# Four first-product quarters in a row, and half of the second product between the score sets

### What is the reference?

```python
p = layer_norm(x) @ proj_w + proj_b
q, k, v, xo = split(p, 4)                      # 16 heads of 8
scores = einsum('bhlm', q, k) * decay          # causal, gamma ** (l - m)
x = x + ((scores @ v) * silu(xo)) @ reto_w + reto_b
h = layer_norm(x)
x = x + gelu(h @ ffn1_w + ffn1_b) @ ffn2_w + ffn2_b    # 128 -> 512 -> 128
```

### Which lines change?

The four quarters of the first product get a bank each (`H`), and are made in one row, ahead of the first score set. The second product is made in two calls, of two quarters of the hidden columns each: one between score sets 0 and 1, one between sets 1 and 2. It adds up in `F[0]` and `F[1]`, where it was made tile by tile in `F[0]` and `F2`. On ScalarE the copy of the values out of `RET` moves ahead of the GELUs, and the third GELU ahead of the copies of set 0. The sign product of a tail goes to `F2`. Waits follow the banks.

```diff
+        H = (F[0], F[1], F2, RET)
...
             def z1_transposes(r):
                 pe.wait_ge(z1_ok, r.count(1, 1))
+                if r.past(2):
+                    pe.wait_ge(res2, r.count(2, -2))
...
-                        if n >= 2:
-                            pe.wait_ge(gelu_ok, f.count(HC, n - 1))
-                        high_passes(F[n % 2][:, :], w1_h[:, fly, w[n]], w1_l[:, fly, w[n]], z2_h[:, :])
+                        if n == 2:
+                            pe.wait_ge(z2_lok, f.count(1, 1))
+                        if n == HC - 1 and has_r:
+                            pe.wait_ge(vt_ok, r.count(1, 1))
+                        high_passes(H[n][:, :], w1_h[:, fly, w[n]], w1_l[:, fly, w[n]], z2_h[:, :])
...
-                        low_pass(F[n % 2][:, :], w1_h[:, fly, w[n]], z2_l[:, :]).then_inc(ffn1_done, 1)
+                        low_pass(H[n][:, :], w1_h[:, fly, w[n]], z2_l[:, :]).then_inc(ffn1_done, 1)
...
-                def ffn2(t):
-                    if t == 0:
-                        pe.wait_ge(gelu_ok, f.count(HC, HC))
-                        pe.wait_ge(z2_lok, f.count(1, 1))
-                    dst = (F[0], F2)[t // PAIR]
-                    for c in range(HC):
-                        mm = nc.tensor.matmul(dst[:, t * P:(t + 1) * P], hid[:, c, t, :], w2[:, fly, c, :],
-                                              start=(c == 0), stop=(c == HC - 1), skip_group_check=True)
-                    if t % PAIR == PAIR - 1:
-                        mm.then_inc(ffn2_done, 1)
+                def ffn2(quarters):
+                    pe.wait_ge(gelu_ok, f.count(HC, quarters.stop))
+                    for t in range(TILES):
+                        for c in quarters:
+                            mm = nc.tensor.matmul(F[t // PAIR][:, t * P:(t + 1) * P], hid[:, c, t, :], w2[:, fly, c, :],
+                                                  start=(c == 0 and t % PAIR == 0), stop=(c == HC - 1),
+                                                  skip_group_check=True)
+                        if t % PAIR == PAIR - 1 and HC - 1 in quarters:
+                            mm.then_inc(ffn2_done, 1)
...
                     pe.wait_ge(gated_ok, r.count(2, h + 1))
-                    if h == 0 and has_f:
-                        pe.wait_ge(res2, f.count(2, 2))
+                    if h == 0 and tail is not None:
+                        pe.wait_ge(yb_ok, tail.group(1, 1))
...
                     ffn1([0, 1])
-                if has_r:
-                    scores(0)
-                if has_f:
                     ffn1([2])
                     ffn1([3])
                 if has_r:
+                    scores(0)
+                if has_f and has_r:
+                    ffn2(range(HC // 2))
+                if has_r:
                     scores(1)
                 if has_f and has_r:
-                    for t in range(TILES):
-                        ffn2(t)
+                    ffn2(range(HC // 2, HC))
...
                 if tail is not None and has_r:
-                    last_product(tail)
+                    last_product(tail, F2)
...
                     output_projection(0)
-                    if tail is not None:
-                        pe.wait_ge(yb_ok, tail.group(1, 1))
                     if not r.final:
                         z1_transposes(r.after(1))
...
                     last_head_keys()
                     keys_by_token()
+                    values()
                     third_head_keys()
                 if has_f:
                     gelu(0)
                     gelu(1)
+                    gelu(2)
                 if has_r:
                     copy_scores(0, 0)
                     copy_scores(0, 1)
                 if has_f:
-                    gelu(2)
                     gelu(3)
...
                     copy_scores(1, 0)
                     copy_scores(1, 1)
-                    values()
                     spread_values()
```

More of the change, by code:

```diff
@@ L351, in z4_transposes, with last_product @@
                 transposes(F[1], Z4).then_inc(z4_tt, 1)
-            def last_product(tail):
+            def last_product(tail, dst):
                 pe.wait_ge(z4_tok, tail.group(1, 1))
                 for t in range(TILES):
-                    mm = nc.tensor.matmul(F[1][:, t * P:(t + 1) * P], z4_t[:, t * P:(t + 1) * P], ws[:, :],
+                    mm = nc.tensor.matmul(dst[:, t * P:(t + 1) * P], z4_t[:, t * P:(t + 1) * P], ws[:, :],
                                           start=True, stop=True, skip_group_check=True)
@@ L364, in ending @@
                 z4_transposes(a)
-                last_product(a)
+                last_product(a, F[1])
                 for h in range(TILES // PAIR):
@@ L436, in ffn2_by_quarter @@
                         for t in range(TILES):
-                            dst = (R[1], F2)[t // PAIR]
+                            dst = (R[1], R[2])[t // PAIR]
                             mm = nc.tensor.matmul(dst[:, t * P:(t + 1) * P], hid[:, c, t, :], w2[:, fly, c, :],
@@ L465, in earlier_tiles @@
                     if t == 0:
-                        pe.wait_ge(vt_ok, r.count(1, 1))
+                        if not has_f:
+                            pe.wait_ge(vt_ok, r.count(1, 1))
                         if r.past(PHASES):
@@ L531, in play @@
                 if tail is not None and not has_r:
-                    last_product(tail)
+                    last_product(tail, F[1])
                 if has_r:
@@ L708, in gelu @@
                         act.wait_ge(ffn2_done, f.count(2, 0))
-                    nc.scalar.activation(hid[:, n, :, :], by_tile(F[n % 2][:, :]), ACT.Gelu,
+                    nc.scalar.activation(hid[:, n, :, :], by_tile(H[n][:, :]), ACT.Gelu,
                                          bias=f1bias[:, fly * HC + n:fly * HC + n + 1]).then_inc(gelu_ok, 1)
@@ L853, in last_normalise, with last_bias @@
                 normalise(Z4, U3[lst.stream], mv4, rs4).then_inc(z4_ok, 1)
-            def last_bias(tail):
+            def last_bias(tail, src):
                 dve.wait_ge(signed, tail.group(1, 1))
@@ L858, in last_bias @@
                     dve.wait_ge(yc_ok, tail.group(1, 0))
-                nc.vector.tensor_tensor(YB[:, :, :], by_tile(F[1][:, :]), over_tiles(row[:, ROW_BI, :]),
+                nc.vector.tensor_tensor(YB[:, :, :], by_tile(src), over_tiles(row[:, ROW_BI, :]),
                                         ALU.add).then_inc(yb_ok, 1)
@@ L889, in ending @@
                 last_norm(b)
-                last_bias(a)
+                last_bias(a, F[1])
                 dve.wait_ge(rs4_ok, b.group(1, 1))
@@ L947, in add_feed_forward @@
                     pair = slice(h * PAIR, (h + 1) * PAIR)
-                    nc.vector.tensor_tensor(dst[fst][:, pair, :], by_tile((F[0] if has_r else R[1], F2)[h][:, :])[:, pair, :],
+                    src = F[h] if has_r else R[1 + h]
+                    nc.vector.tensor_tensor(dst[fst][:, pair, :], by_tile(src[:, :])[:, pair, :],
                                             X[fst][:, pair, :], ALU.add).then_inc(res2, 1)
@@ L1064, in play @@
                 if tail is not None and not has_r:
-                    last_bias(tail)
+                    last_bias(tail, F[1])
                 if has_f:
@@ L1103, in play @@
                 if tail is not None and has_r:
-                    last_bias(tail)
+                    last_bias(tail, F2)
                 if has_r:
```

### What does the profiler show before the change?

How to read it: one execution, slowest core, us unless ns; L and a number is a source line. 1 busy time by engine, 2 the same in 40 slices (tenths; PEclk the granted TensorE clock), 3 DMA queues, 4 the chain that set the end, 5 groups by cost and what they waited for, 6 DMA issues and landing times.

```text
span 750.7 us, 31101 instructions
## 1 busy us (share of the span) xinstructions
PE 719.2 (96%) x12992; PEld 606.3 (81%) x12992; DVE 607.8 (81%) x2229; ACT 501.0 (67%) x947; POOL 328.1 (44%) x390
## 2 busy tenths in 40 slices
PE   4799999999999999999999999999999999999974
PEld 3777788888888888888888888888888888888863
DVE  4677778888888888888888888888888888888767
ACT  3576577677766577776767767666777667777620
POOL 6422225255363535425462462635345264634532
PEclk9799999999999999999999999999999999999996
DMA  5010000001010100101000010101001010010000
GB/s 171 3 30 2 3 3 3 3 2 31 2 31 3 31 3 3 30 3 30 3 27 7 3 30 3 32 3 30 4 2 31 3 30 3 6 28 2 17 16 28
DMA packets 19483, 13.06 MB, mean 17 GB/s; under 512 B 784, under 2 KB 18576, under 8 KB 19344
## 3 DMA queue, kind: packets, MB, share of 16 engines
q1 hardware_dynamic: 17616, 9.49, 4.4%
q10 hardware_dynamic: 1728, 1.59, 0.7%
HBM read 6.88 MB, written 4.19 MB: 15 GB/s over the span
## 4 chain that ended last, share of the span: by engine, by line
PE 93%; DVE 3%; issue 1%; DMA 1%; ACT 0%; POOL 0%; POOLq 0%; DVEq 0%; ACTq 0%
PE R L459 18%; PE F L500 16%; PE F L488 6%; PE F L319 5%; PE RET L488 5%; PE F L311 5%; PE R L311 5%; PE F L315 4%; PE F L312 4%; PE R L315 4%; PE R L312 4%; PE F L512 3%; PE RET L474 2%; PE F L474 2%; PE R L512 2%; PE RET L319 2%
## 5 line engine op out<-in xcount | busy, mean ns | idle before, releaser
L1159 POOL TENSOR_TENSOR rs<-vv,power 128x4 f32<-128x4 f32 (+1 forms) x144 | 127.5, 885 | 352.7 <-DVE vv L793 331.0
L1022 DVE TENSOR_TENSOR S<-R,con 128x256 f32<-128x256 f32 (+1 forms) x224 | 127.0, 570 | 53.1 <-PE R L459 46.9
L459 PEld LDWEIGHTS R<-qd,kx 32*128 32x128 f32 x4096 | 127.5, 188 | 34.0 <-DVE S L1022 14.2
L459 PE MATMUL R<-qd,kx 32*128 32x128 f32 (+3 forms) x4096 | 141.6, 275 | 5.9 <-DVE S L1022 3.9
L685 ACT ACTIVATE S<-R 128x384 f32<-128x384 f32 x192 | 91.3, 491 | 65.0 <-PE R L459 60.2
L500 PE MATMUL F<-w,hid 128*128 128x128 f32 x992 | 119.0, 278 | 0.0
L500 PEld LDWEIGHTS F<-w,hid 128*128 128x128 f32 x992 | 113.1, 192 | 1.3
L1155 POOL TENSOR_TENSOR X<-X,row 128x512 f32<-128x512 f32 x64 | 82.0, 1282 | 35.8 <-DVE Z L787 23.0
L709 ACT ACTIVATE hid<-F,f1bias 128x512 f32<-128x512 f32 x128 | 84.4, 686 | 4.8 <-PE F L315 2.7
L591 ACT ACTIVATE z_h<-F 128x512 fp32r<-128x512 f32 x64 | 38.3, 598 | 73.6 <-PE F L319 73.6
L696 ACT COPY vx<-vb 32x512 f32<-32x512 f32 x128 | 78.3, 612 | 1.1
(11 more groups left out here) (118 smaller groups left out, 1399.0 us busy)
## 6 DMA issues: line engine op xcount, KB each, us to landing
xin<-x_dram SPq DMA_DIRECT2D x16, 256.0 KB, 3.9
out_dram<-OUT SPq DMA_DIRECT2D x15, 256.0 KB, 2.5
w<-ffn_w_dram ACTq DMA_DIRECT2D x2, 512.0 KB, 7.3
wp<-proj_w_dram ACTq DMA_DIRECT2D x1, 512.0 KB, 4.7
row<-rows_dram SPq DMA_DIRECT2D x1, 512.0 KB, 9.4
con<-consts_dram SPq DMA_DIRECT2D x1, 370.0 KB, 5.2
out_dram<-OUT SPq DMA_DIRECT2D x2, 128.0 KB, 1.8
wo_in<-reto_w_dram SPq DMA_DIRECT2D x1, 128.0 KB, 6.3
```

Source lines behind the costliest of these rows:

```text
L459: mm = nc.tensor.matmul(window(R[g][:, 0:S_TILE], c), kx[quad(g), t * CHUNKS + c, :, :], queries, start=True, stop=True, skip_group_check= ...
L1022: nc.vector.tensor_tensor(S[t][:, banks, 0:n], RB[:, banks, 0:n], causal, ALU.mult).then_inc(masked, 1)
L1159: nc.gpsimd.tensor_tensor(dst, src, power[:, 0:dst.shape[1]], ALU.pow).then_inc(done, 1)
```

### How long did it take before?

| what | before |
|---|---|
| time, median of three (range) | 753.57 us (753.28 to 754.2) |
| time of the profiled execution | 752.49 us |
| its span | 750.7 us |
| TensorE matmuls busy (PE) | 719.2 us, 96% |
| TensorE weight loads busy (PEld) | 606.3 us, 81% |
| VectorE busy (DVE) | 607.8 us, 81% |
| ScalarE busy (ACT) | 501.0 us, 67% |
| GpSimd busy (POOL) | 328.1 us, 44% |
| mean granted TensorE clock | 0.983 |
| chain that ended last | 93% PE, 3% DVE |
| TensorE's waits by what ended them, the longest in total | transposes for normalised rows 8.4 us in 4 waits; the first weights' load 6.8 us in 1; scores for masks 3.9 us in 2 |

### Did it help?

Change in run time: +1.2%.

| what | before | after |
|---|---|---|
| time, median of four (range) | 753.48 us (753.28 to 754.2) | 762.91 us (761.65 to 764.68) |
| ratio, 95% interval | | 1.0121 (1.0108 to 1.0133) |
| span of the profiled execution | 750.7 us | 759.9 us |
| PE busy | 719.2 us | 723.4 us |
| mean granted TensorE clock | 0.983 | 0.982 |

The change made the kernel 1.2% slower. These are lines of the page after: TensorE's busy time, and the chain of work that ended last.

The account below looks back on a forecast made before the run. TensorE was taken to bound the kernel, with its instructions unchanged; joints saving 0.20 us and costing 0.10 us a turn give 3.1 us in 31 turns. Predicted 750.4 us, range 746.5 to 753.8.

Parts of the forecast that it names:

- What bounds it: TensorE, busy 719.2 of 750.7 us, bounds the kernel; a turn costs its instructions with their joints; only joints change.
- The gain, a net 0.10 us a turn from joints: First product in one stretch saves 0.20 us a turn; cutting the second product costs 0.10; 3.1 us in 31 turns.
- the second entry and exit: Joints into and out of the scores from cutting the second product in two: estimated at 0.10 us a turn.
- New waits are covered: Half the second product, 1.9 us, between score sets hides masks and copies, where half a microsecond did before.
- The other side: VectorE's late chain: masks delayed 0.6 us beyond slack in half the turns, more in others, giving 757 us; slower 0.13.

Follow-up runs that it names:

- The first padding: Kernel before with seven more VectorE statistics instructions, into a tile nobody reads, after the final norm's application in turns that end a group: 754.76 us, ratio 1.0011.

### Why was the prediction wrong?

A gain of 3.1 us was predicted, to 750.4 us; the kernel took 762.91 us where it was 753.48.

The main cause: with the change, half of the second product (1.98 us) stands between score sets 0 and 1, so set 1 starts 3.90 us ahead of set 2 where it was 5.69. VectorE takes its queue in order, and behind the masks of set 1 it has the final norm's application, the residual add and the first norm. In the turns that end a group this no longer fits. Set 2 is masked 0.8 us late; ScalarE's last copy of set 2 and the tanh behind it wait for that mask, so the gate (the silu factor of the retention) is 0.8 us late; GpSimd's queue behind the gate is late, and in the next turn the second norm (ahead of the feed-forward) is late and TensorE waits at its transposes: 5.95 of the 8.55 us that the 26 steady turns lost, with 0.90 more ahead of them and 1.71 in front of that turn. With VectorE alone reordered (the norm's statistics ahead of set 0's masks, its application ahead of set 1's) and TensorE as changed, these waits went and the kernel took 751.74 us, 0.9967 of before. With TensorE's old order and 2.2 us of idle work put on VectorE at that place it took 762.76 us, 1.0121 of before. The waits at the second norm came there too (13.01 us in 13 turns, 13.78 with the change, 7.83 before); that the total is the same is chance, since 3.0 us of it lie elsewhere, between score sets 2 and 3.

Point by point:

- *What bounds it.* The prediction said that TensorE was busy 96% and had no waits in the steady turns, so that a turn costs its instructions with their joints. That was true of the kernel before. It doesn't say how far the other engines are from becoming the limit, and VectorE, at 81%, was 0.42 us away from it at set 2 of a turn that ends a group.
- *The gain, a net 0.10 us a turn from joints (what TensorE loses where it goes from one kind of product to another).* This term was wrong: it is zero. The two stretches of the first product did become one, from 3.24 to 3.04 us in the turn shown, the 0.20 us that was predicted. But two halves of the second product take 1.98 us each, 3.96 in place of 3.77, so that the second entry and exit together cost 0.19 us and not the 0.10 that was put down for them. The prediction found no entry in front of the second product, but the trace before has one inside that row: the first matmul starts 0.21 us ahead of the second, and the others follow every 0.11. The stretch from first product to set 2 took 9.06 us in a turn without a group's end before and 9.05 after, 9.90 and 9.89 in one with it (the sums over 13 turns, divided). The joints went with the edges of the score sets, and there are as many sets with as many stretches between them as before. The Trainium skill says in TensorEngine Tiling (Array Packing), Key Properties, that a change of tiling mode drains TensorE. By that rule the scores, which use 32 rows at a time, pay for each change to and from full matmuls, whichever product stands beside them. The trace agrees for the second product, with 0.10 us on each side (0.21 us at its first matmul and 0.20 at its last, 0.11 between the others), and for the first product's end, 0.33 us to a score set and 0.23 to the next pass. The first product's start doesn't tell: its first pass takes 0.34 us behind a score set, but as long behind full 128-row transposes.
- *New waits are covered.* Half of the second product, now between sets 0 and 1, was to hide the masks and copies, where "half a microsecond" had done so. This step failed, and it cost the 9 us. The half microsecond was misread: 1.59 us of the first product stood there. The time from set 0 to set 1 did grow, from 2.62 to 3.01 us. But it was taken from the time between sets 1 and 2, which fell from 4.79 to 3.01 us, and from 5.69 to 3.90 in a turn that ends a group. The prediction didn't count what else VectorE does there besides the masks, and there its work is longest.
- *The other side.* A late VectorE was named as the strongest way to a loss, with 757 us, and held unlikely. The engine was right, the path was not: the copies of set 2 weren't held up by the spread values put ahead of them, but by VectorE's mask. And the slack was read at the wrong place, in a turn that doesn't end a group and at the last mask (0.44 us, and 0.28 after; in the turn that ends a group 0.10 after, and no wait shows there). The turn that ends a group has the 1.1 us of the final norm more.

Set 0's later place, the first suspect, is not the cause: with set 0 put back between quarters 2 and 3 and the second product still in halves, the waits at the second norm stayed (14.21 us in 13 turns against 13.78). Nor are the statistics of the norm: moved alone ahead of set 0's masks they left 13.80, and the kernel took 760.85 us, 1.0081 of the kernel before on the same chip. What wasn't tried is the application moved alone, so how much of the recovery needs the statistics early is open.

### What carries over to other kernels?

When TensorE is busy without a pause, moving a piece of its work from one gap to another can gain nothing by itself, as here, and takes time from what an in-order engine does in the gap that got shorter. Before such a move, list for each gap between two results the whole queue of the engine that reads them, in the heaviest turn and not in the typical one. If the queue is longer than the new gap, move that engine's independent work into the gap that grew, together with the move: here this was worth the difference between 1.0121 and 0.9967.

### What did the runs show of the hardware?

- Small VectorE instructions stalled beside GpSimd's. `vv`, 2 elements in each partition, took 1.18 us in place of 0.17 and ended at 484.12, when GpSimd's output, begun just ahead of it, ended at 484.10. The gate took 1.69 us in place of 0.69 beside GpSimd's input copy. The Trainium skill says in SBUF — State Buffer, Who interferes with whom, that VectorE instructions in a two-port mode, or with two inputs in SBUF while GpSimd's reads SBUF, and GpSimd's share a port pair that one holds for its whole instruction. The trace agrees for the gate, which has two such inputs, and for `vv`, if that ran in a two-port mode, which no view shows. In the changed kernel 0.4 us of set 2's lateness came in this way (`minus`, 0.61 us in place of 0.17, beside GpSimd's `U`).
- How abruptly slack ends: in the kernel before, 7 more statistics instructions between score sets 1 and 2 (1.44 us) cost 0.1%, and 11 (2.22 us) 1.2%.
- Statistics instructions overlap in a row: 11 took 2.22 us, 0.20 each, where the mean of one on the page before is 283 ns. The first padding was too small because it was sized by the mean.
